# The skip term's products of the mixer moved out of the B-C step and into the FFN product ahead of it

**Trace summary.** How to read it: one execution, slowest core, us unless ns; L and a number is a source line. 1 busy time by engine, 2 the same in 40 slices (tenths; PEclk the granted TensorE clock), 3 DMA queues, 4 the chain that set the end, 5 groups by cost and what they waited for, 6 DMA issues and landing times. The chain is left out here.

```text
span 2975.7 us, 41796 instructions
## 1 busy us (share of the span) xinstructions
PE 2750.2 (92%) x15104; PEld 2015.2 (68%) x15104; DVE 1679.5 (56%) x4305; ACT 1159.2 (39%) x2509; POOL 948.6 (32%) x1460
## 2 busy tenths in 40 slices
PE   5888999999999999999999987999999999999988
PEld 3556667667566676676665565777877777878766
DVE  3554464663745646637445346666666666666653
ACT  3664464562644645626445012222222222222220
POOL 2433122221221222212213044444444444444422
PEclk8889999999999999999999888999999999999989
DMA  5755545444536454445455510010101010102011
GB/s 157 197 167 157 167 104 163 124 113 145 129 82 174 109 154 125 113 144 124 94 143 153 172 43 1 4 54 3 55 4 54 5 54 2 56 1 57 2 27 29
DMA packets 103631, 272.29 MB, mean 92 GB/s; under 512 B 12122, under 2 KB 23514, under 8 KB 101122
## 3 DMA queue, kind: packets, MB, share of 16 engines
q1 hardware_dynamic: 102706, 269.55, 33.6%
q10 hardware_dynamic: 720, 0.07, 0.0%
HBM read 168.40 MB, written 50.33 MB: 74 GB/s over the span
## 5 line engine op out<-in xcount | busy, mean ns | idle before, releaser
L664 DVE CUSTOM_DVE_ANT_0 ps_attn<-ps_attn,later_keys 128x512 f32<-128x512 f32 (+3 forms) x1024 | 485.9, 512 | 403.0 <-PE ps_attn L837 400.7
L474 POOL TENSOR_SCALAR_AFFINE_SELECT pt<-pt 128x512 f32<-128x512 f32 x256 | 165.4, 648 | 905.1 <-ACT pt L561 903.9
L561 ACT ACTIVATE pt<-ps_attn 128x512 f32<-128x512 f32 (+1 forms) x704 | 385.9, 560 | 102.1 <-PE ps_attn L865 90.4
L1559 PE MATMUL ps_mixer<-m_w_hi,m_xt_hi 128*128 128x512 f32 x1024 | 421.2, 411 | 1.6 <-DVE m_xt_lo L1341 1.6
L576 ACT ACTIVATE ps_attn<-ps_attn,top 128x512 f32<-128x512 f32 (+1 forms) x512 | 312.6, 611 | 247.1 <-DVE top L664 245.1
L1560 PE MATMUL ps_mixer<-m_w_hi,m_xt_lo 128*128 128x512 f32 x1024 | 406.4, 397 | 0.0
L1561 PE MATMUL ps_mixer<-m_w_lo,m_xt_hi 128*128 128x512 f32 x1024 | 405.8, 396 | 0.0
L865 PE MATMUL ps_attn<-q_stack,k_stack 97*128 97x512 f32 (+3 forms) x1024 | 314.4, 360 | 37.2 <-DMA q_stack<-top_rows 25.7
L837 PE MATMUL ps_attn<-k_stack,q_stack 96*128 96x512 f32 (+3 forms) x1024 | 306.6, 352 | 38.6 <-DMA q_stack<-q_lo 15.0
L1241 ACT CAST m_xt_hi<-ps_mixer 128x512 fp32r<-128x512 f32 x192 | 104.1, 589 | 494.0 <-PE ps_mixer L1554 493.8
L837 PEld LDWEIGHTS ps_attn<-k_stack,q_stack 96*128 96x128 f32 x1024 | 175.5, 195 | 129.1 <-ACT ps_attn L576 72.8
(11 more groups left out here) (216 smaller groups left out, 4937.0 us busy)
## 6 DMA issues: line engine op xcount, KB each, us to landing
xr<-in_a_x SPq DMA_DIRECT2D x64, 512.0 KB, 6.8
q_stack<-q_hi SPq DMA_DIRECT2D x128, 256.0 KB, 5.6
wq_hi<-wq_split SPq DMA_DIRECT2D x56, 512.0 KB, 3.9
wq_lo<-wq_split SPq DMA_DIRECT2D x56, 512.0 KB, 4.6
q_stack<-q_lo SPq DMA_DIRECT2D x64, 256.0 KB, 6.8
wo_hi<-wo_split SPq DMA_DIRECT2D x8, 2048.0 KB, 8.3
wo_lo<-wo_split SPq DMA_DIRECT2D x8, 2048.0 KB, 13.1
x<-xr SPq DMA_DIRECT2D x32, 512.0 KB, 2.8
```

Of the source, the lines that this page charges most:

```text
L561: nc.scalar.activation(pt[k][:, heads[0]:heads[0] + len(heads), :].rearrange("p j t -> p (j t)"), ps[:, ST0 + n % 2, 0:width * len(heads)] ...
L664: mm = nc.vector.tensor_tensor_reduce(part, part, later_keys[:, T - width:T], 1.0, NO_SCORE, ALU.add, ALU.min, top[:, j * TILES + i:j * TI ...
L1559: nc.tensor.matmul(out, a_hi, b_hi, start=first, stop=False)
```

**Starting point.**

- median of 3 runs: 2989.56 us (2985.69 to 2994.57)
- profiled execution, its own time: 2977.39 us
- span of its profile: 2975.7 us
- mean granted TensorE clock: 0.958 of full speed
- TensorE matmul busy (PE): 2750.2 us, 92% of the span
- VectorE busy (DVE): 1679.5 us, 56%
- ScalarE busy (ACT): 1159.2 us, 39%
- GpSimd busy (POOL): 948.6 us, 32%

**Task.**

```python
# attention: x = x + attn(layernorm(x)); then, for the mixer:
xBC = silu(causal_conv(xBC, conv_w, conv_b))
xs, Bm, Cm = xBC[..., :DIN], xBC[..., DIN:DIN + DST], xBC[..., DIN + DST:]
# per step t: h = dA_t * h + dBx_t * B_t ; y = einsum('bhpn,bn->bhp', h, C_t)   (forward and backward)
y = shifted(y_fw) + shifted(y_bw)
y = y + xs * repeat(xs @ fcD_w.T + D, HD)        # the skip term; fcD_w is 4 x 256
yz = y * silu(z)
y = yz * rsqrt(mean(yz ** 2) + 1e-05) * norm_w
h = y @ out_w.T
# FFN: base = x @ W_base.T + b_base, plus a low-rank update folded into the weights
```

**Patch.** The products for `xs @ fcD_w.T` leave `h_cb` and become a stage of their own, `h_fcd`, in two parts of two tiles each (eight of the sixteen instructions). The second half of the FFN product that stands ahead of `h_cb` is cut into three pieces of 3, 3 and 2 chunks, and one part of `h_fcd` stands after the first piece and one after the second. No product is added or removed. `h_fcd` waits for the same semaphores as before (`xf_done`, `z_done`), only earlier; the signal `y_ready` of the FFN product comes with its last piece. The other engines' code is unchanged.

```diff
--- before.py
+++ after.py
@@ -1007,20 +1007,22 @@
         ("gemm", (3, 0), 0), ("add", (3, 0), 0), ("turn", (3, 1)), ("h_in", 0), ("gemm", (3, 0), 1), ("h_conv", 0, 0),
         ("moments", (3, 2)), ("add", (3, 0), 1), ("norm", (3, 2)), ("gemm", (3, 1), 0), ("turn", (3, 2)), ("h_conv", 0, 1),
         ("gemm", (3, 1), 1), ("add", (3, 1), 0), ("moments", (3, 3)), ("h_gates", 0), ("norm", (3, 3)), ("add", (3, 1), 1),
-        ("gemm", (3, 2), 0), ("turn", (3, 3)), ("h_turn", 0), ("add", (3, 2), 0), ("moments", (1, 0)), ("gemm", (3, 2), 1),
-        ("norm", (1, 0)), ("h_cb", 0), ("turn", (1, 0)), ("h_weight", 0), ("add", (3, 2), 1), ("gemm", (3, 3), 0), ("h_mix", 0), ("h_norm", 0),
+        ("gemm", (3, 2), 0), ("turn", (3, 3)), ("h_turn", 0), ("add", (3, 2), 0), ("moments", (1, 0)), ("gemm", (3, 2), 1, 0),
+        ("h_fcd", 0, 0), ("gemm", (3, 2), 1, 1), ("h_fcd", 0, 1), ("gemm", (3, 2), 1, 2), ("norm", (1, 0)), ("h_cb", 0), ("turn", (1, 0)), ("h_weight", 0), ("add", (3, 2), 1), ("gemm", (3, 3), 0), ("h_mix", 0), ("h_norm", 0),
         ("moments", (1, 1)), ("h_sum", 0), ("add", (3, 3), 0), ("norm", (1, 1)), ("gemm", (3, 3), 1), ("h_back", 0), ("turn", (1, 1)),
         ("add", (3, 3), 1), ("h_scale", 0), ("gemm", (1, 0), 0), ("moments", (1, 2)), ("norm", (1, 2)), ("h_out", 0),
         ("turn", (1, 2)), ("add", (1, 0), 0), ("h_in", 1),
         ("gemm", (1, 0), 1), ("h_conv", 1, 0), ("add", (1, 0), 1), ("moments", (2, 0)), ("gemm", (1, 1), 0),
         ("add", (1, 1), 0), ("norm", (2, 0)), ("h_conv", 1, 1), ("gemm", (1, 1), 1), ("turn", (2, 0)), ("add", (1, 1), 1),
         ("moments", (2, 1)), ("h_gates", 1), ("norm", (2, 1)), ("gemm", (1, 2), 0), ("h_turn", 1), ("turn", (2, 1)),
-        ("moments", (1, 3)), ("add", (1, 2), 0), ("norm", (1, 3)), ("gemm", (1, 2), 1), ("turn", (1, 3)), ("add", (1, 2), 1), ("h_cb", 1),
+        ("moments", (1, 3)), ("add", (1, 2), 0), ("norm", (1, 3)), ("gemm", (1, 2), 1, 0), ("h_fcd", 1, 0), ("gemm", (1, 2), 1, 1), ("h_fcd", 1, 1),
+        ("gemm", (1, 2), 1, 2), ("turn", (1, 3)), ("add", (1, 2), 1), ("h_cb", 1),
         ("gemm", (1, 3), 0), ("h_weight", 1), ("h_mix", 1), ("h_norm", 1), ("add", (1, 3), 0), ("moments", (2, 2)), ("h_sum", 1),
         ("gemm", (1, 3), 1), ("norm", (2, 2)), ("h_back", 1), ("add", (1, 3), 1), ("moments", (2, 3)), ("h_scale", 1),
         ("down", (2, 0)), ("norm", (2, 3)), ("h_out", 1), ("turn", (2, 2)),
     ]
     Y0, XT0, DOWN, UP0 = 0, 2, 1, 5
+    PIECE_ENDS = (3, 6, CH)
 
     with ExitStack() as ctx:
         def sb(name, shape, dt=F32):
@@ -1113,7 +1115,7 @@
 
         downs_ahead, gemms_ahead = {}, {}
         for name, i, what, *part in plan:
-            if name == "gemm" and part == [1]:
+            if name == "gemm" and part in ([1], [1, len(PIECE_ENDS) - 1]):
                 downs_ahead[index[(i, *what)]] = len(gemms_ahead)
             elif name == "down":
                 gemms_ahead[index[(i, *what)]] = len(downs_ahead)
@@ -1560,20 +1562,22 @@
                     nc.tensor.matmul(out, a_lo, b_hi, start=False, stop=False)
                     return nc.tensor.matmul(out, a_hi, b_lo, start=False, stop=last)
 
-                def gemm(e, h):
+                def gemm(e, h, piece=None):
                     g, s = gemms.index(e), e % 3
-                    pe.wait_ge(xlo_done, 2 * (e + 1))
-                    if g:
-                        pe.wait_ge(y_added, 2 * (g - 1) + h + 1)
-                    if h == 1 and downs_ahead[e]:
-                        pe.wait_ge(h_done, 2 * downs_ahead[e])
+                    if not piece:
+                        pe.wait_ge(xlo_done, 2 * (e + 1))
+                        if g:
+                            pe.wait_ge(y_added, 2 * (g - 1) + h + 1)
+                        if h == 1 and downs_ahead[e]:
+                            pe.wait_ge(h_done, 2 * downs_ahead[e])
                     cols = slice(h * HALF, (h + 1) * HALF)
-                    for k in range(CH):
+                    for k in range(PIECE_ENDS[piece - 1] if piece else 0, CH if piece is None else PIECE_ENDS[piece]):
                         if g == 0 and h == 0:
                             pe.wait_ge(wlo_done, k + 1)
                         mm = split_product(ps[:, Y0 + h, :], xt_hi[:, k, s, :], xt_lo[:, k, s, :], w_hi[:, k, cols],
                                            w_lo[:, k, cols], k == 0, k == CH - 1)
-                    mm.then_inc(y_ready, 1)
+                    if piece in (None, len(PIECE_ENDS) - 1):
+                        mm.then_inc(y_ready, 1)
 
                 def down(e):
                     n, cols = kind2.index(e), turned_pair(e)
@@ -1640,6 +1644,14 @@
                                                          x_feat[:, m, t * P:(t + 1) * P], con["ident"][:, :])
                         mm.then_inc(xtok_ready, 1)
 
+                def h_fcd(q, pair):
+                    pe.wait_ge(xf_done, 2 * (q + 1))
+                    pe.wait_ge(z_done, 2 * q + 2)
+                    for t in range(2 * pair, 2 * pair + 2):
+                        for m in range(2):
+                            nc.tensor.matmul(ps[:, 5, 256 + t * NH:256 + (t + 1) * NH], x_feat[:, m, t * P:(t + 1) * P],
+                                             par["fcd_t"][:, m, :], start=(m == 0), stop=(m == 1))
+
                 def h_cb(q):
                     pe.wait_ge(bc_done, 2 * (q + 1))
                     pe.wait_ge(z_done, 2 * q + 1)
@@ -1647,11 +1659,6 @@
                         cols = slice(t * P, (t + 1) * P)
                         mm = nc.tensor.matmul(ps[:, 4, cols], b_feat[:, cols], c_feat[:, cols], start=True, stop=True)
                     mm.then_inc(cb_ready, 1)
-                    pe.wait_ge(z_done, 2 * q + 2)
-                    for t in range(TILES):
-                        for m in range(2):
-                            nc.tensor.matmul(ps[:, 5, 256 + t * NH:256 + (t + 1) * NH], x_feat[:, m, t * P:(t + 1) * P],
-                                             par["fcd_t"][:, m, :], start=(m == 0), stop=(m == 1))
                     pe.wait_ge(reach_done, q + 1)
                     for d, between in ((0, "later"), (1, "earlier")):
                         n = TILES * NH * L
@@ -1712,6 +1719,8 @@
                         down(event(i, what))
                     elif name == "up":
                         up(i, what)
+                    elif name == "h_fcd":
+                        h_fcd(2 * i + what, *part)
                     elif name in hydra:
                         hydra[name](2 * i + what)
```

**Forecast.** In the mixer, TensorE's work and clock were taken to set the time. Gains of 3 us (even passes) and 12 us (odd), minus 2.5 us, sum to 12.5 us; with some falls remaining, 10 us: 2979.5 us, range 2967 to 2993 us.

**Outcome.** About level: a run takes 0.47% less time than it did.

The changed kernel took 2964.59 us (median of 15 runs, 2956.28 to 2978.86) against 2983.59 us for the kernel before (15 runs, 2964.96 to 2994.57). The ratio is 0.9953 with a 95% interval of 0.9938 to 0.9968: about 14 us faster, 9.5 to 18.5 us by the interval. The two medians alone lie 19 us apart, which is slightly more than the interval of the ratio allows; the ratio is the figure used here. The profiled executions are 17.1 us apart in span, 2958.6 against 2975.7 us, and the mean granted clock went from 0.958 to 0.962.

The account below looks back on a forecast made before the run.

Parts of the forecast that it names:

- order of signals: Rival in the experiments, no chance given: decay products directly behind B-C serve VectorE in better order; the clock is a side effect.
- The clock falls behind the burst, and the change removes most falls: FFN product behind the skip-term burst: falls in eleven of sixteen passes, two twice as long, 13 times 1.7 = 22 us.
- Cutting the burst in two, with full-width products between, removes the falls: Skip-term burst of about 1.8 us: two of about 0.9 us with full-width products between should remove most falls.
- A fall in an odd pass costs its full 1.7 us: Odd passes, B-C to mixer product: five passes with seven units of 1.7 us give 12 us.
- A fall in each of six even passes is worth about 0.5 us, since TensorE then waits for VectorE: Even passes: without a fall TensorE waits 1.22 us for the mixer matrix; six passes give only 3 us.
- The extra switches between products cost 2.5 us: TensorE, every pass: two more changes of product at about 0.08 us each take 2.5 us back.
- VectorE's chain in odd passes, though held up by about 1 us, still fits: Odd passes: chain loses about 1 us, TensorE comes 1.7 us sooner; some 3.9 us spare for the first mixer tile.
- The case against the change: Later B-C result delays VectorE's chain about 1 us in each of sixteen passes, falls remain: about 3007 us; slower with 0.11.

**Why the prediction was right.**

The forecast was 2979.5 us, a gain of about 10 us on the 2989.56 us of three runs, with a range of 2967 to 2993 us. The ratio of 0.9953 (0.9938 to 0.9968) is a gain of 14 us, and on 2989.56 us it gives 2975.5 us. The median itself, 2964.59 us against 2983.59 us in 15 runs each, lies below the range by 2.4 us, as the kernel before also came out 6 us lower than in its first three runs. **The main cause: TensorE's clock no longer falls to 1.2 GHz behind the B-C step.** The B-C step is the short stretch of transposes, B-C products, sixteen skip-term instructions of four columns and decay products. In the fourteen hydra passes from the second to the fifteenth the kernel before showed eleven such falls, nine losing the equivalent of 1.7 us at full clock and two losing 3.4 us; the changed kernel shows none behind that step. Giving the skip-term products 128 columns, in their old place and order, gave as much (2964.9 us, ratio 0.9937, 0.9919 to 0.9955), and moving them ahead of the B-C products, which gives the new order of signals but leaves the falls, gave nothing (2979.92 us, ratio 0.9997, 0.9984 to 1.001). Passes in which the clock did not fall took the same before and after the change to within 0.1 us, 80.77 and 80.86 us or 66.09 and 66.10 us. So neither the order of the signals nor the amount of work explains the gain.

Point by point, with passes counted from 0:

- **The clock falls behind the burst, and the change removes most falls: right, on the low side.** The forecast took 2.5 us off its sum of 12.5 us for falls that would remain; behind the B-C step none did.
- **Cutting the burst in two, with full-width products between, removes the falls: only half right.** With the sixteen instructions unbroken inside the FFN product the kernel took 2961.68 us (ratio 0.9935, 0.9913 to 0.9957), and with two halves on the two sides of the B-C products it took 2976.78 us (0.9992, 0.9973 to 1.0011). The division is neither needed nor enough; the burst had to leave the stretch of transposes, B-C and decay products.
- **A fall in an odd pass costs its full 1.7 us: right, it cost 1.6 us.** From the B-C product to the mixer product, odd passes took 9.00 us without a fall, 10.6 us with a single one and 12.2 us with a double one. The five odd passes with falls gave back 11.2 us; I had 12.
- **A fall in each of six even passes is worth about 0.5 us, since TensorE then waits for VectorE: right in kind for five, wrong for the sixth.** Five even passes took 0.33 to 1.35 us more with a fall than the 11.13 us of one without, 3.5 us together. In the sixth, pass 14, TensorE does not wait for VectorE, and the whole 1.6 us came back. Together that is 5.1 us where I had 3. The waits for VectorE's mixer matrix grew from 11.4 us in 5 times to 17.5 us in 8 times. A line of the changed kernel's timeline shows what remains of such a pass, a wait of 1.22 us, the same as in the undisturbed even pass before:

```profile
2256.56 2.37 PE L1677 MATMUL ps_mixer<-m_mixer,m_tok 128*64 128x128 f32 x32 [1.22 <-DVE m_mixer L1452]
```

- **The extra switches between products cost 2.5 us: too high.** I took two switches of 0.08 us in all sixteen passes. From one B-C product to the next, an odd pass without a fall went from 80.77 to 80.86 us and an even one from 66.09 to 66.10 us, some 0.7 us for the passes from the second to the fourteenth.
- **VectorE's chain in odd passes, though held up by about 1 us, still fits: it fits, but the 1 us was 1.8 us.** The chain is the row of VectorE's steps that ends in the mixer matrix. VectorE needs about 0.62 us (2.50 / 4) for one tile of the mixer matrix. In pass 7 of the kernel before, the first tile was done at 2325.38 + 0.62 = 2326.0 and TensorE took it at 2329.96, 3.96 us later; after the change it is done at 2319.97 and taken at 2320.63, 0.66 us later. The timeline of VectorE after the change:

```profile
2315.41 0.61 DVE L1420 TENSOR_TENSOR m_cb_fw<-ps_mixer,m_c_before 128x448 f32<-128x448 f32 x1
...
2319.35 2.50 DVE L1452 TENSOR_TENSOR m_mixer<-m_cb,m_weight 128x512 f32<-128x512 f32 x4
```

  The chain starts at 2315.41, the B-C product at 2313.32: 2.09 us, just as before (2321.44 and 2319.35). It started without a wait for TensorE, right behind VectorE's own work, which itself had moved back with the transposes behind the FFN product. So the chain starts the full 1.8 us later after the z product ahead (2315.41 - 2296.15 = 19.26 us, against 2321.44 - 2303.98 = 17.46 us), TensorE asks 1.5 us sooner (24.48 against 25.98 us after it), and together they take 3.3 of the 3.96 us to spare. TensorE still starts the mixer product without a wait. By these figures anything beyond a further 0.66 us taken from TensorE in this place would end in a wait for VectorE; no run tried it.

- **A loss that I did not count.** In the changed kernel the clock fell once elsewhere, behind a wait of 2.23 us for VectorE at 1905 us, and cost 1.6 us (that pass took 75.12 us from its mixer product to the next B-C product, the other odd ones 73.55 us). The kernel before had the same wait of 2.22 us there without a fall. The kernel with the whole burst in the product and the one with 128 columns showed a fall in the same place too. The kernels that had a fall behind the B-C step of pass 1 had none here, and those without one had it here; why is open. The line of that wait and the two stretches behind it, in the changed kernel:

```profile
1905.21 1.21 PE L1556 MATMUL ps_mixer<-m_ident,m_xn 128*128 128x128 f32 x8 [2.23 <-DVE m_xn L1336]
```
```profile
1905.00:1908.00 3.00, 2.79 (x11) 1.75 (x12) 2.83 (x6) 1.14 (x2) 2.76 (x4) 0.67 0.00 0
1908.00:1911.00 3.00, 3.00 (x10) 1.79 (x9) 2.97 (x6) 0.00 (x0) 0.81 (x3) 0.76 0.00 0
```

From the second to the start of the fifteenth pass the sum is 11.2 + 3.5 - 0.7 - 1.6 = 12.4 us, against 12.2 us between the two profiles. The fifteenth pass gives another 1.6 us, as its fall is gone. That makes 14.0 us where the forecast's sum had 12.5: the even passes gave 2.1 us more and the switches cost 1.8 us less than I had, the odd passes gave 0.8 us less and the fall that I did not count took 1.6 us. That the sum came within 1.5 us is in part luck, as these errors pull both ways. The case against the change was added up as 3007 us; sixteen times 1 us and 2.5 us on 2989.56 us make 3008 us. The 3.3 us by which the mixer itself began earlier in the profile are ahead of the changed code and are no part of this account. The rest of the spread between the medians (19 us) and the ratio (14 us) is not resolved: runs of the same kernel lie up to 30 us apart.

The Trainium skill, in "TensorE: Matmul & The Clock Gate", section "What's actually happening", says that the clock gate is set by how busy TensorE has been recently, and names two states, 1.2 and 2.4 GHz. The traces agree in that only two levels are seen, 0.50 and 1.00. But in the two stretches of 3 us behind the B-C step of pass 7, where the clock fell, the profile counts TensorE as busy for all 3.00 us of each. The profile's busy time need not be what the gate takes for busy; what the runs show is that in this kernel a full row of busy time was no protection, and that 128 columns instead of 4 in the same sixteen instructions were.

**What to carry to other kernels.**

Look at the granted clock in stretches of a few microseconds behind every run of small products, even where the engine shows no idle time, and count the falls before judging what a product costs: here the sixteen instructions took 1.8 us and the products behind them lost another 1.7 or 3.4 us of full-clock time in eleven passes of fourteen. Place products of few columns among full-width ones, away from transposes and other short products; in this kernel cutting them up was not necessary. Then price what the clock gives back by who waits next: in passes where VectorE is late, a fall of 1.7 us was worth 0.3 to 1.4 us, where it was not late 1.6 us.

**What the runs showed of the hardware.**

- At the same number of weight loads, in the same place, products of 128 columns took 1.89 us and those of 4 columns 1.81 us, and only the latter were followed by a fall of the clock: with the wider products 0 passes of fourteen had one, with the narrow ones 11. With the wider products it took 963.41 us instead of 976.43 us from the second to the fifteenth pass.
- Sixteen four-column instructions in one burst of 1.84 us, with full-width products on both sides, were followed by no fall in fourteen passes. In the stretch of transposes, B-C and decay products they were followed by a fall in 11 of fourteen passes when they stood behind the B-C products, in 13 when they stood ahead of them, and in 11 when half stood on either side.
- The falls came in two sizes, 1.7 and 3.4 us of lost full-clock time, and not in every pass of the same code: in the kernel before, passes 5, 6 and 13 (counted from 0) had none, with the halves around the B-C products passes 5, 7 and 11 had none. Why one pass is spared was not tried.
